# Four graph layers: the fourth h projection ahead of the turned sums of the graph behind

## The diff under test

H 3 moves in the ring from behind the three bk to between den and bk 0. So bk 0, 1, 2 use the fourth, first and second of the four banks in place of the third, fourth and first, H 3 the third in place of the second, and every wait for a free bank follows the ring. den, HT and all that stands behind HT keep their banks. Two waits at the handover to layer 1 are fitted to the new places. `TASK` numbers the tasks without den and bk, and keeps its order.

```diff
-RING = (("H", 2), ("den", 0), ("bk", 0), ("bk", 1), ("bk", 2), ("H", 3), ("HT", 0), ("HT", 1), ("HT", 2), ("D", 0),
+RING = (("H", 2), ("den", 0), ("H", 3), ("bk", 0), ("bk", 1), ("bk", 2), ("HT", 0), ("HT", 1), ("HT", 2), ("D", 0),
         ("Z", 0), ("C", 0), ("Z", 1), ("Z", 2), ("Z", 3)) + AHEAD
 NR = len(RING)
 
-TASK = {key: n for n, key in enumerate(AHEAD + RING[:1] + RING[5:15])}
+TASK = {key: n for n, key in enumerate(AHEAD + RING[:1] + RING[2:3] + RING[6:15])}
@@ -743,7 +743,7 @@
                 pe.wait_ge(m_scaled, 1)
-                pe.wait_ge(back_free, (B - 2) * NBACK + BACK["bk", 0] + 1)
+                pe.wait_ge(task_free, B * NTASK)
                 mtask(0, 0, KC)
@@ -752,7 +752,6 @@
-                pe.wait_ge(back_free, (B - 1) * NBACK + BACK["bk", 0] + 1)
                 mtask(0, 0, KC + 2)
```

## What the kernel has to compute

```python
# x (16, 512, 384) float32, adj (16, 512, 512) bool; 12 heads of 32
def gat(feat_in, adj, W, b, w_src, w_dst, H_w, H_b):        # layers 0, 2 and 3
    h = einsum('bnd,ade->bane', feat_in, W)
    th = tanh(h)
    attn = einsum('bane,aeo->bano', th, w_src) + swapaxes(einsum('bane,aeo->bano', th, w_dst), 2, 3)
    attn = where(attn >= 0, attn, 0.2 * attn)
    attn = softmax(where(~adj[:, None], -999.0, attn), axis=-1)
    out = elu(heads_to_columns(einsum('banm,bame->bane', attn, h) + b))
    gate = sigmoid(feat_in @ H_w.T + H_b)
    return gate * out + (1.0 - gate) * feat_in

for layer in (gat0, mha1, gat2, gat3):                      # mha1: masked attention, 6 heads of 64
    x = x + layer(relu(layernorm(x)), adj)
```

## Where the time went without the edit

| | |
|---|---|
| median of 3 runs | 3250.59 us (3248.62 to 3250.94) |
| profiled execution: time, span | 3251.38 us, 3249.6 us |
| granted TensorE clock, mean | 0.995 of full speed |
| TensorE (PE) busy | 3131.5 us, 96% |
| VectorE (DVE) busy | 2650.2 us, 82% |
| ScalarE (ACT) busy | 1698.9 us, 52% |
| GpSimd (POOL) busy | 1672.4 us, 51% |
| chain that ended last | PE 90%, DVE 4%, ACT 3%, issue 2% |
| eviction of one H tile on ACT (L793) | 192 times, mean 491 ns |
| scaling of o on POOL (L1377) | 46 times, mean 2781 ns; idle before them 485.7 us |

### Profiler output for the unedited kernel

One profiled execution on the slowest core, in us unless ns is written; L12 is line 12 of the kernel. 1 busy time (PEld: TensorE's weight loads), 2 busy tenths in 40 slices (PEclk: granted clock), 3 DMA queues, 4 the chain that ended last, 5 costly groups with the idle time before them and its releaser, 6 DMA issues.

```text
span 3249.6 us, 54278 instructions
## 1 busy us (share of the span) xinstructions
PE 3131.5 (96%) x18528; PEld 1549.3 (48%) x18528; DVE 2650.2 (82%) x5102; ACT 1698.9 (52%) x3155; POOL 1672.4 (51%) x919
## 2 busy tenths in 40 slices
PE   7999999998999999999999699999999999999996
PEld 3444444435555555555555344444444444444442
DVE  5899999997776667666676389999999999999998
ACT  3444454546666666666665345544444445444443
POOL 3566666663333333333333256666666666666665
PEclk9999999999999999999999899999999999999999
DMA  3233323331111010110011323323333333333331
GB/s 126 104 130 130 129 103 128 120 130 43 33 43 56 33 33 33 60 39 33 33 33 40 118 92 121 130 111 123 130 130 128 122 125 129 120 114 129 130 114 69
DMA packets 117813, 304.11 MB, mean 94 GB/s; under 512 B 7008, under 2 KB 91360, under 8 KB 99232
## 3 DMA queue, kind: packets, MB, share of 16 engines
q1 hardware_dynamic: 114464, 296.63, 24.5%
q10 hardware_dynamic: 3200, 5.60, 0.5%
HBM read 250.70 MB, written 51.51 MB: 93 GB/s over the span
## 4 chain that ended last, share of the span: by engine, by line
PE 90%; DVE 4%; ACT 3%; issue 2%; DMA 1%; POOL 0%; SPq 0%; DVEq 0%; ACTq 0%; POOLq 0%
PE bank L526 23%; PE bank L556 15%; PE bank L559 15%; PE bank L664 7%; PE bank L697 5%; PE bank L676 5%; PE bank L685 4%; PE bank L707 4%; PE bank L657 3%; PE bank L581 2%; DVE wts L1124 2%; PE bank L519 2%; PE bank L532 2%; PE bank L536 1%; DVE k_parts L1231 1%
## 5 line engine op out<-in xcount | busy, mean ns | idle before, releaser
L1124 DVE SCALAR_TENSOR_TENSOR wts<-vb,ucol,bank 128x512 f32<-128x512 f32 x2304 | 1528.3, 738 | 109.5 <-PE bank L559 91.7
L526 PE MATMUL bank<-wcat,hnT 128*128 128x384 f32 x2304 | 801.4, 495 | 3.3 <-ACT hnT L789 3.3
L556 PE MATMUL bank<-wts,negm 128*32 128x512 f32 x4608 | 674.6, 597 | 15.3 <-DVE wts L1124 15.2
L559 PE MATMUL bank<-wts,negm 128*3 128x512 f32 x4608 | 669.8, 594 | 0.0
L1453 POOL TENSOR_SCALAR hn<-zb,rinv 128x512 f32<-128x512 f32 x384 | 266.1, 694 | 663.2 <-DVE rinv L1254 366.6
L526 PEld LDWEIGHTS bank<-wcat,hnT 128*128 128x128 f32 x2304 | 421.3, 191 | 369.4 <-issue 85.3
L1377 POOL TENSOR_TENSOR o<-o,rcp 128x1536 f32<-128x1536 f32 x46 | 127.9, 2781 | 485.7 <-ACT o L829 485.7
L1262 DVE COPY wts<-bank 128x512 f32<-128x512 f32 x384 | 260.3, 678 | 134.7 <-PE bank L685 133.6
L983 ACT ACTIVATE zb<-accT,nmax 128x512 f32<-128x512 f32 x384 | 276.2, 719 | 147.6 <-DVE nmax L1246 142.9
L793 ACT ACTIVATE hb<-bank 128x384 f32<-128x384 f32 x192 | 94.4, 491 | 432.3 <-PE bank L526 432.3
L1246 DVE CUSTOM_DVE_ANT_0 accT<-bank,negm 128x512 f32<-128x512 f32 x384 | 263.5, 686 | 57.7 <-PE bank L676 54.3
(11 more groups left out here) (100 smaller groups left out, 4193.8 us busy)
## 6 DMA issues: line engine op xcount, KB each, us to landing
vb<-vd SPq DMA_DIRECT2D x144, 1024.0 KB, 6.3
out<-res SPq DMA_DIRECT2D x64, 768.0 KB, 3.6
xin<-out SPq DMA_DIRECT2D x46, 768.0 KB, 4.5
maskb<-adj_t SPq DMA_DIRECT2D x48, 512.0 KB, 7.0
res<-out SPq DMA_DIRECT2D x16, 768.0 KB, 4.5
xin<-x SPq DMA_DIRECT2D x14, 768.0 KB, 4.5
maskb<-adj SPq DMA_DIRECT2D x16, 256.0 KB, 7.3
wcat<-gat_w ACTq DMA_DIRECT2D x2, 1152.0 KB, 9.1
```

Of the source, the lines that this page charges most:

```text
L526: last = nc.tensor.matmul(bank[:, 0:D], hnT[:, c, n * P:(n + 1) * P], wcat[:, c, cols], start=c == 0, stop=c == KC - 1)
L556: nc.tensor.matmul(acc[32 * q:32 * q + 32, :], vals[:, s, t, Q * g + q, :], wts[:, v % 2, tt, q, :], start=t == 0, stop=t == NT - 1, tile_ ...
L559: last = nc.tensor.matmul(den[32 * q:32 * q + GROUPS, :], dden[:, s, t, Q * g + q, 2 - g:5 - g], wts[:, v % 2, tt, q, :], start=g == 0 and ...
L1124: last = nc.vector.scalar_tensor_tensor(out=wts[:, v % 2, tt, q, :], in0=vb[:, Q * g + q, :], scalar=ucol[:, s, t, Q * g + q:Q * g + q + 1 ...
```

## Expected

The prediction took TensorE as the bound in the GAT layers. 42 periods x 1.5 us = 63 us were added to 3250.6, giving 3314 us, range 3275 to 3345.

## Timing with the edit

The edit cost 2.4% of the run time.

The changed kernel takes 3330.06 us (median of 5 runs, 3328.93 to 3331.13) beside 3250.04 us for the kernel before: a ratio of 1.0245, 95% interval 1.0231 to 1.0259. The span of the profiled execution grew from 3249.6 to 3328.5 us, the granted clock is 0.995 as before. The file is one line shorter, so most lines behind the change have a number lower by one.

What follows compares the result with a forecast made beforehand.

Steps and rivals of the forecast that it cites:

- TensorE gains about nothing ahead of HT: At HT on TensorE: its bank waits for H3's late eviction, so the 0.26 us wait is hardly reduced.
- All three o evictions slip by 1.73 + 0.49 = 2.2 us: On ScalarE: turned sum 1.73 us later behind H3, plus 0.49 for a mean H eviction, delays the o evictions.
- A slack of 0.70 us takes part of it, 1.5 us a period is left: Between normalization end (512.83) and transposes (513.53): slack absorbs 0.70 of 2.2 us; 1.5 us falls on TensorE.
- Faster if the chain slips by less than the slack: Eviction chain slips under 0.70 us, only the gain is left: 12 us, about 3238 us; chance of faster 0.08.
- The gain of 12 us: At HT on TensorE: the wait for H3's eviction saved, 48 x 0.26 us.

## Afterwards

### Why the prediction was right on the cause and short on its size

**The main cause.** With the fourth h projection ahead of the turned sums, GpSimd's scaling of o starts 2.32 us later in each period (4.90 us after the eviction of den, 2.58 before). Behind it GpSimd runs, nearly without a gap, its bias, the two small operations for the normalization and the two skip products; the normalization on ScalarE waits for the last, and the transposes of the next hn on TensorE wait for that. TensorE waited there in no steady period before, and about 1.1 us a period after, 42 times. The period grew from 43.22 to 44.97 us, and 42 x 1.75 = 73.5 us of the 80 us lie there; the rest lies at the start (1.4 us before the first eviction of den) and around layer 1 (3.8 us). With the skip products moved out of this chain, and all else as in the changed kernel, it took 3265.3 us in place of 3330.1, while the same move in the kernel before left it at 3251.6. With nothing but the scaling of o made 1.86 us late, the kernel before took 3309.0 us.

**"TensorE gains about nothing ahead of HT": right.** The wait of HT for the eviction of H 3 was 12.2 us over 48 periods and is 11.4 us. ScalarE evicts in its own order, and the copy of the first attention sums stands ahead of H 3 and waits for the first turned sum, which now comes later. With that copy put behind the o evictions the wait of HT was gone in the steady periods, and the kernel took 3293.0 us: slower than before all the same, for T had become the place that sets the pace, and what is saved ahead of it is waited for there.

**"All three o evictions slip by 1.73 + 0.49 = 2.2 us": right in sum, 2.32, with both terms off.** The copy into accT, which bk 0 releases, starts 0.44 us after the eviction of den before (536.44 - 536.00) and 2.38 us after (512.65 - 510.27): bk 0 comes 1.94 us later, and not 1.73. The o evictions start 0.93 us (536.93 - 536.00) and 3.24 us (513.51 - 510.27) after that of den, 2.31 us later: the eviction of H 3 in front of them adds 0.37 us, and not 0.49. That the two errors nearly cancel was luck. With the copy put behind the o evictions the slip was 1.45 us, 0.87 less. That is no share of H 3's eviction alone: there it was out of the way when the first turned sum came, and the o evictions no longer stood behind the copy, as they had in the kernel before too.

**"A slack of 0.70 us takes part of it, 1.5 us a period is left": this step was mis-sized; 1.75 us was left.** The slack was read from the end of the normalization (512.83) to the first weight load of the transposes (513.53). But their first matmul came 0.32 later, at 513.85, and in the changed kernel load and matmul start together, 0.06 us after the normalization: that slack was 1.0 us. Against it stands a wait that the sum did not have. ScalarE evicts three Z tiles behind the normalization, and the third of the transposes T needs the bank of one of them; the row of T breaks into eight and four with a wait of 0.17 us between (1.09 + 0.17 + 0.66), and T lasts 1.92 us from first start to last end in place of 1.47. So 2.30 - 1.00 + 0.45 = 1.75. The error of 0.25 us over 42 periods is 10.5 of the 16 us between the forecast of 3314 and the 3330 measured; the others are edges of the layers that the sum left out.

**"Faster if the chain slips by less than the slack": did not come about,** but the changed kernel with the skip products out of the chain shows what would have been left of the gain. It stands 14 us above its control, 3265.3 to 3251.6, and its steady period is 0.11 us longer. The gain of 12 us counted on the wait of HT going away; as ScalarE's order stood, it didn't go. Of the 16.3 us between the profiled executions of these two kernels, 4.8 us are a side effect: at the handover from layer 2 to layer 3 the moved skip products come late and hold up the scaling of o in two periods, more so than in the control. Why about 5 us more are lost around layer 1 stays open.

**VectorE was no part of the main cost.** Its addition of epsilon to the variance, 128 x 4, takes 0.61 us before and 2.92 after, and it ends within 0.05 us of the end of GpSimd's bias in each steady period of both kernels. The page "SBUF — State Buffer" of the Trainium skill (section "SBUF: two separate sides") says that VectorE in a two-port mode and GpSimd take a shared pair of ports in turn, each for a whole instruction. The trace agrees in that the addition doesn't end while the bias runs; that the addition runs in such a mode is shown by no run here. By that rule a later bias costs VectorE 2.3 us a period, and its busy time did grow, from 2650.2 to 2746.2 us. But with the skip products first the addition was held just as long (2.92 us), and the period was 43.33 us, 0.11 above the kernel before: VectorE had nearly all of that time to spare.

### What to carry to other kernels

When a task moves in the order of one engine, walk the new order on the engine that empties its banks too, with every wait that stands between: here a copy that was harmless behind bk 0 became a block when bk 0 came later. Then follow what starts when the last moved buffer is free: a chain on an engine that is half idle (GpSimd, 51% busy) can have only a microsecond to spare at the place where TensorE needs its end. A slack read at one instruction is not yet the slack of the group: look for the evictions that stand behind the late one, and for the buffers that they free.

### What the runs showed of the hardware

VectorE's variance addition on 128 x 4 elements took 0.17 us in the attention layer, 0.61 us in the steady GAT periods before and 2.92 us after, and in the steady periods it ended with GpSimd's bias of o. Its bn_stats ahead of it, 1.93 us for four, took the same before and after, and none of the weights operations changed (738 ns on the mean in both).

Two-input operations of GpSimd on f32 differed in their time by the element. The extra sum in front of the scaling of o, both of whose inputs were the same 344 columns of hbias repeated three times, took 1.909 us for 1032 elements a partition, 1.85 ns each. The scaling of o, by one factor for each 32 columns, took 2.78 us for 1536, 1.81 ns each. The bias of o, with one row repeated for the four node tiles, took 3.47 us, 2.26 ns each, as long as the sum of skip and hn with two full inputs (3.46 us, 2.25 ns). So a repeated input alone does not make an operation shorter; what does was not separated. The delay had been sized at 2.3 us, the rate of the slower ones, and so its run came out below the 3317 us that had been expected of it.
